# Storing the scatter table's zero rows during the attention pass in place of the edge-MLP pass

**Profiler page.** How to read it: one execution, slowest core, us unless ns; L and a number is a source line. 1 busy time by engine, 2 the same in 40 slices (tenths; PEclk the granted TensorE clock), 3 DMA queues, 4 the chain that set the end, 5 groups by cost and what they waited for, 6 DMA issues and landing times. The chain is left out here.

```text
span 6873.9 us, 86541 instructions
## 1 busy us (share of the span) xinstructions
PE 4130.4 (60%) x20096; PEld 3360.2 (49%) x20096; DVE 3817.2 (56%) x10334; ACT 2049.8 (30%) x4691; POOL 4711.3 (69%) x5009
## 2 busy tenths in 40 slices
PE   4466666626666666468888886333443355555556
PEld 4465556525555555346655655333333255555544
DVE  7777777775666665665555555111111165555555
ACT  2588888722111111144444444111111000000003
POOL 1677777626777777567777774577777777777741
PEclk7678878758888888666777777555555577777768
DMA  3344444504455555322222222332233233333330
GB/s 92 109 131 133 131 130 133 106 19 125 132 132 132 135 133 136 39 66 69 69 68 69 68 69 21 91 76 76 76 77 76 62 104 102 102 103 101 104 50 19
DMA packets 469091, 629.73 MB, mean 92 GB/s; under 512 B 117872, under 2 KB 324329, under 8 KB 468597
## 3 DMA queue, kind: packets, MB, share of 16 engines
q0 software_dynamic: 155776, 345.75, 20.4%
q1 hardware_dynamic: 312822, 278.45, 15.6%
HBM read 485.92 MB, written 141.12 MB: 91 GB/s over the span
## 5 line engine op out<-in xcount | busy, mean ns | idle before, releaser
L679 POOL DMA_INDIRECT e_ring<-table,gather_i x1760 | 1858.0, 1056 | 553.8 <-issue 544.2
L1611 POOL DMA_INDIRECT rows_by_src<-rs_out,key x880 | 866.6, 985 | 324.9 <-issue 262.9
L679 POOL DMA_INDIRECT at_ring<-keys_values,gather_i x880 | 862.5, 980 | 302.1 <-issue 236.1
L679 POOL DMA_INDIRECT bw_ring_f<-table,gather_i x880 | 876.8, 996 | 274.1 <-issue 267.9
L1586 PE MATMUL rs_ph<-nodes,rs_hot_t 128*128 x1760 | 451.5, 438 | 710.9 <-ACT rs_out L1598 659.8
L1586 PEld LDWEIGHTS rs_ph<-nodes,rs_hot_t 128*128 128x128 f32 x1760 | 389.0, 326 | 773.3 <-issue 773.2
L1231 PE MATMUL e_pa<-e_msg,e_hot 128*128 128x128 f32 x3520 | 619.1, 333 | 173.2 <-DVE e_msg L1337 163.7
L1231 PEld LDWEIGHTS e_pa<-e_msg,e_hot 128*128 128x128 f32 x3520 | 567.1, 244 | 205.6 <-DVE e_msg L1337 196.3
L1575 DVE TENSOR_SCALAR rs_hot_t<-rs_rows,part 128x512 f32<-128x512 bf16 x220 | 118.0, 537 | 988.4 <-PE rs_ph L1586 972.2
L1656 PE MATMUL bw_paf<-bw_ring_f,bw_hot_f 128*128 128x128 f32 x1760 | 369.8, 377 | 476.4 <-issue 398.2
L1656 PEld LDWEIGHTS bw_paf<-bw_ring_f,bw_hot_f 128*128 128x128 f32 x1760 | 319.9, 273 | 520.8 <-issue 432.7
(11 more groups left out here) (407 smaller groups left out, 9416.1 us busy)
## 6 DMA issues: line engine op xcount, KB each, us to landing
rows_by_src<-e_filler SPq DMA_DIRECT2D x220, 260.0 KB
bw_ring_r<-rows_by_src SPq DMA_DIRECT2D x220, 260.0 KB
at_rows<-local_rows SPq DMA_DIRECT2D x220, 128.0 KB
e_ring<-table,gather_i POOLq DMA_INDIRECT x1760
e_rows<-local_rows SPq DMA_DIRECT2D x220, 128.0 KB
rs_rows<-local_rows SPq DMA_DIRECT2D x220, 128.0 KB, 3.4
e_attr<-edge_attr SPq DMA_DIRECT2D x880, 25.0 KB
at_ring<-keys_values,gather_i POOLq DMA_INDIRECT x880
```

Source lines behind the costliest of these rows:

```text
L679: pool.indirect_dma_start(ring[:, r, u, :], None, table, bass.IndirectOffsetOnAxis(index, 0)).then_inc(arrived[r], 16)
L1611: pool.indirect_dma_start(table, bass.IndirectOffsetOnAxis(place, 0), out[:, r, u, :], None, bounds_check=SLOTS - 1, oob_is_err=False).the ...
```

**Timings so far.**

| | before |
|---|---|
| time, median of 3 | 6868.9 us |
| profiled execution's own time | 6875.61 us |
| its span | 6873.9 us |
| GpSimd busy | 4711.3 us (69%) |
| TensorE busy | 4130.4 us (60%) |
| VectorE busy | 3817.2 us (56%) |
| ScalarE busy | 2049.8 us (30%) |
| filler stores | 220 issues of 260.0 KB |
| bytes by DMA, mean rate | 629.73 MB, 92 GB/s |

**Task.**

```
# layer 0: attention
ex = jnp.exp(alpha - m[dst])
agg = jax.ops.segment_sum(w[:, :, None] * (v[src] + e), dst, num_segments=n)
# layer 1: edge MLP
h = jax.nn.relu(jnp.concatenate([x[src], x[dst], edge_attr], axis=-1) @ W1.T + b1)
agg = jax.ops.segment_sum(h @ W2.T + b2, dst, num_segments=x.shape[0])
# layer 2: filter
agg = jax.ops.segment_sum(c[:, None] * (W * h1[src]), dst, num_segments=h.shape[0])
# layer 3: gated
a_in = _seg_mean(feat_in[src], dst, N)
a_out = _seg_mean(feat_out[dst], src, N)
h = _gru_cell(jnp.concatenate((a_in, a_out), axis=1), h, ...)
```

**Modification.** The SBUF tile with the filler rows is now made at the beginning of the attention pass, by two VectorE memsets ahead of the others. SP stores batch k of the table in step k of the attention pass, behind the load of local rows, and waits for all stores at the end of it. The edge-MLP pass no longer has the tile, its memsets, its stores, or its wait for them.

```
 stage_attention
+        filler, blank, filled = sb("filler", [P, U, REV]), sem("blank"), sem("filled")
 ...
                     sp.dma_start(pen[:, n % 2, 0:P], breaks).then_inc(pens_in[n % 2], 16)
+                if k == 0:
+                    sp.wait_ge(blank, 2)
+                sp.dma_start(c.by_src[k:k + 1, :, :, :].rearrange("one p u f -> p (one u) f"), filler[:, :, :]).then_inc(filled, 16)
+            sp.wait_ge(filled, 16 * BATCHES)
 ...
+            dve.memset(filler[:, :, :], 0.0).then_inc(blank, 1)
+            dve.wait_ge(blank, 1)
+            dve.memset(filler[:, :, F + 1:REV], float(NOWHERE)).then_inc(blank, 1)
 stage_edges, layer 1
-            filler, filled = sb("filler", [P, U, REV]), sem("filled")
 ...
-                if layer == 1:
-                    if is_first(k):
-                        sp.wait_ge(start, 3)
-                    sp.dma_start(c.by_src[bass.ds(k, 1), :, :, :].rearrange("one p u f -> p (one u) f"), filler[:, :, :]).then_inc(filled, 16)
 ...
-                sp.wait_ge(filled, 16 * BATCHES)
 ...
-                dve.memset(filler[:, :, :], 0.0).then_inc(start, 1)
-                dve.wait_ge(start, 2)
-                dve.memset(filler[:, :, F + 1:REV], float(NOWHERE)).then_inc(start, 1)
```

**Forecast.** Both passes were taken as bound by GpSimd's issue of gathers, not DMA bandwidth. From 6868.9, 6 off the edge MLP's backlog, 3 added for attention's end and 2 off for gathers gave 6864 us, range 6838 to 6896.

**After the run.** Run time stayed within half a per cent, up by 0.15%.

| | before | after |
|---|---|---|
| time, median of 36 runs each | 6870.32 us | 6879.86 us |
| range of those runs | 6863.36 to 6882.22 | 6864.27 to 6890.91 |
| ratio after / before | | 1.0015, 95% interval 1.001 to 1.002 |
| span of the profiled execution | 6873.9 us | 6880.3 us |

The change made the kernel slower by about 10 us. A slight gain was forecast (6864 us). Runs of one kernel differ by several us here, so both were run 36 times; the three runs of before that stood ahead of the prediction had a median of 6868.9.

What follows compares the result with a forecast made beforehand.

Steps and rivals of the forecast that it cites:

- the middle of the passes: Attention and edge MLP: both bound by GpSimd's issue of gathers, 880 steps each, with SP's stores beside that path.
- the ring of four batches: Gathers in attention: the ring, some 20 us of gathers, hides a few us of later landing.
- a share of 0.6 and 180 GB/s: Attention's DMA with some 50 GB/s moved in, from 0.46 and 133 GB/s; engines not filled.
- 3 us for attention's end: End of attention, loaded at 0.52 share over a window whose gathers stop midway: 3 us added.
- 8 us of gains: Edge MLP without its stores: 6 us off the backlog at its end, 2 us gained on its gathers.
- 6 us off the edge MLP's backlog: Edge MLP's end: 20 us from last gather to use of its rows, part of it filler; 6 us off.
- 2 us off its gathers: Edge MLP's gathers: calmer pass shifts VectorE against them, 20 ns on 880, 18 us either way; forecast 2 us gained.
- The way to the other side: Attention's gathers land late or in bursts, GpSimd waits: 26 us less 6, giving 6889 us; chance of slower 0.27.
- VectorE's work as the prediction has it: Gathers in all passes: VectorE's work, whose moment depends on when gathers land, lengthens them, not the stores; filter pass 1055 ns.

Runs made afterwards that it cites:

- run 36: No single run but a count: the kernels before and after the change were each timed 36 times, medians 6870.32 and 6879.86 us.

**Why the prediction was wrong: the stores were priced by the middle of the pass, and the end pays.**

**Main cause.** The 220 stores were moved from the edge-MLP pass to attention, and the kernel went from 6870.32 to 6879.86 us (ratio 1.0015, 1.001 to 1.002). What costs is the stores of attention's last steps. With the same 220 stores in attention but none in its last 12 steps, the kernel was at 1.0006 of before, twice (0.9997 to 1.0015 and 0.9996 to 1.0015): by the middle values more than half of the loss is gone, though the intervals overlap that of the change. With 24 more of them moved into those 12 steps it was at 1.0027 (1.0017 to 1.0036), 20.5 us over before. Put in order, none, 12 and 36 stores at the end gave 1.0006, 1.0015 and 1.0027. The first and the last of these, timed on one chip, are 16.8 us apart (6869.73 and 6886.48 us) with intervals that don't meet: that a store costs more at the end is shown there, and that it explains the change's own 10 us follows by lying between.

**Right: the middle of the passes.** The prediction said that both passes are bound by GpSimd's issue of gathers and that the ring of four batches hides the moved traffic. In attention's window 300-1300 us a gather took 982 ns before and 984 after, with 0.30 us between them, while the DMA share rose from 0.46 to 0.59 (600-1000 us). The estimate was a share of 0.6 and 180 GB/s; the profile has 0.59 and 181.

**The steps that failed: 3 us for attention's end, and 8 us of gains.** The forecast added 3 us for attention's end and took 8 us off for a calmer edge MLP. It lay 5 us under before, the measurement 9.5 us over: of the 14.5 us between them some 5 are the first term, 8 the second, and the rest is within the noise.

For the first term, the profile of before showed a DMA share of 0.52 over 1300-1400 us, and the prediction noted that gathers stop midway. It did not divide by the part in use. In 1310-1360 us the kernel before had 0.83 share at 84 GB/s, while 213-1310 us had 0.46 at 132: the DMA engines were nearly full with less data, so there was little room left for a store. With stores in both passes, so that only attention differs from before, the cost was 7.6 us (ratio 1.001, 1.0001 to 1.0019, which is 0.7 to 13 us), against the 3 us of the sum.

The path by which it comes is SP's load of local rows, which now lies among the stores. In the profile of the changed kernel SP took 1.4 to 2.8 us for each issue of a load or a store there. ScalarE waited 13.67 us for local rows, and GpSimd behind it 9.16 us for the ring. Attention's last sum came 14.7 us later (1391.80 to 1406.51). Between 1300 and 1370 us ScalarE's waits for local rows added up to 0.6 to 2.6 us in the four profiled executions without stores in attention's last steps, to 6.7 to 20.1 in the three with 12 of them, and to 31.0 with 36. The load that ended the 13.67 us wait was issued at 1330.01 us behind a store and used at 1347.80, 17.8 us later, where the kernel before used such a load after 8.3 us. The Trainium skill, DMA: Bandwidth & Descriptors, section Queues, rings and completion order, says that on each DMA engine a queue's descriptors are consumed in ring order. The trace agrees with that, but can't tell it from engines that are simply full; stores on another queue than the loads were not tried. SP's wait for all stores at the end of attention is not what costs: its next transfer began 1.33 us after the last sum both before (1393.13) and after (1407.84).

**Why attention's end was full.** The last 26 tiles are padding, and all their lanes gathered row 6249. With 128 different rows in each of those tiles, and nothing else changed, the kernel before had 0.38 share at 110 GB/s in 1310-1345 us instead of 0.84 at 91, and took 6813.27 us (ratio 0.9925). The stores then moved attention's last sum from 1375.57 us to 1376.48 in one execution and to 1379.89 in another, and in both GpSimd had no wait for its ring and ScalarE waited 0.8 us or less for local rows. So the wait was seen only where the repeated row and the stores came together.

**A loss that comes in some executions.** The changed kernel was profiled twice. One execution had the 9.16 us wait and a span of 6880.3 us, the other had none, with the last sum at 1391.67 and a span of 6863.9. The kernel with stores in both passes, whose attention is the same, had none either, with the last sum at 1387.56. Both executions without the wait were the fastest of their sets; in how many of the others it comes is not known. Even in these two the stretch from attention's last gather to its last sum was 51.4 and 49.8 us, against 47.7 to 48.7 in the four executions without stores in the last steps. A single profile would have given either verdict.

**The gains that weren't there.** The prediction took 6 us off the edge MLP's backlog and 2 us off its gathers. The backlog, from the last gather's start to the use of its rows, was 19.1 to 20.3 us in three profiled executions with the edge MLP's stores and 18.2 to 21.2 in five without: no change. It too is made by the repeated row, which stayed: with the padding rows spread and the stores in both passes it was 2.4 us (2790.89 to 2793.33). Two kernels that differ only by the edge MLP's stores, with attention's end free, took 6868.92 us with them and 6869.73 without; with attention's stores up to its end they took 6884.93 with them and 6889.48 without. Neither pair shows a gain. So the sum 6868.9 - 6 + 3 - 2 should have read about 0 for the edge MLP and 8 for attention.

**The way to the other side was named with the wrong mechanism.** It was said that GpSimd might wait for its ring or meet VectorE's work more often, 30 ns on each of 880 gathers. Waits for the ring came, but only in the last batches, and no 30 ns on all.

**What stays open.** With the padding rows spread, the changed kernel (0.9941, 0.9928 to 0.9955) and the kernel before (0.9925, 0.9911 to 0.9938) were 14 us apart by their medians though attention's ends were equal, and stores in both passes gave 0.9923. That looks as if the edge MLP did lose 10 us without its stores; the two pairs with the repeated row still there show 0.8 and 4.6 us, the same way but within their noise. Against it, the edge MLP took 1196 to 1203 us from its first gather to its last in five profiled executions without stores and 1200 to 1209 in three with them, all with the repeated row. Its gathers had means of 1052 to 1076 ns over the whole pass in eleven profiled executions, 1052 to 1070 with stores and 1056 to 1076 without. What lengthens them, VectorE's work as the prediction has it or something else, no run shows, and the cause of the 14 us was not found.

**What to carry to other kernels.**

A pass's average DMA share says nothing of its last microseconds: before moving traffic into a pass, read share and GB/s of the end in slices of 10 to 50 us, over the part in which transfers run. A transfer that can be done at any time belongs in the middle of a pass, not in its last steps, where a late load can no longer be made up for. One profile can't judge a change of 0.2%: two executions of the changed kernel had spans 16.4 us apart. And a padding index clamped to one row is itself a cost: spreading it took the kernel before from 6867.22 to 6813.27 us, more than five times what the change under study moved.

**What the runs showed of the hardware.**

Gathers that all read one row of the table are slow: 0.84 DMA share for 91 GB/s against 0.38 for 110 GB/s with different rows (1310-1345 us). In attention their rows were used 15.2 us after the last gather's issue ended, against 4.6 us with different rows; in the edge MLP 19.4 us, against 1.6.

SP's time to issue a transfer isn't constant. In the changed kernel's attention pass the median was 0.46 us for a load and for a store; in 1327-1346 us, at 0.90 DMA share, the seven loads and stores took 1.39 to 2.81 us each. The share alone doesn't set it: in the second execution, at 0.97 share (1320-1340 us), they took 0.46 to 2.51 us, and most stayed under 1 us.
